# Query units in alternating batch order, and attend matmuls of two units in the two column halves of TensorE

## The edit

Query unit v is batch v % 2 and column block v // 2, where it was batch v // 4 and block v % 4. `attend` runs four times in a pair in place of eight: once for each column block, with its eight matmuls alternating between the two batches, and so between the two column halves; it waits for both units of the block. `combine` for both batches runs at rounds 76 and 77 in place of 69 and 86; the waits on bank B1 are changed to the new order, and the first query transpose waits for both parts of `mt`. ScalarE's copy into `eqt` waits for the attend of the block before, and some rounds of the table are shifted.

```diff
--- before.py
+++ after.py
@@ -56,9 +56,9 @@
         "weights_b": [23, 24, 24, 24], "fold": [101, 101, 105, 107, 109, 111, 114, 116], "x_turn": [6], "qkv": [13],
         "qk_turn": [15], "scores": [27, 31, 33, 37], "prob_turn": [33, 37, 41, 45], "values": [41, 50],
         "project": [54, 57], "c_turn": [22], "keys": [41, 45, 49, 53, 57, 62, 65, 69],
-        "keys_turn": [48, 49, 53, 57, 62, 65, 69, 73], "context": [52, 61, 68, 75], "combine": [69, 86],
+        "keys_turn": [48, 49, 53, 57, 62, 65, 69, 73], "context": [52, 61, 68, 75], "combine": [76, 77],
         "queries": [73, 77, 79, 85, 89, 93, 97, 101], "queries_turn": [79, 85, 89, 93, 97, 101, 105, 109],
-        "attend": [83, 87, 94, 100, 100, 104, 108, 112], "o_var": [117], "o_spread": [128], "x2_turn": [141],
+        "attend": [88, 98, 106, 113], "o_var": [118], "o_spread": [128], "x2_turn": [141],
         "logits": [143], "hidden": [151, 155], "hidden_turn": [163, 171], "shared": [176, 179, 191, 195],
         "routing": [193],
     },
@@ -67,7 +67,7 @@
         "fold": [104, 104, 107, 108, 110, 113, 116, 118], "x_turn": [10], "qkv": [13], "qk_turn": [18],
         "scores": [27, 31, 33, 37], "prob_sum": [31, 33, 37, 41], "residual_a": [61], "finish_a": [67],
         "c_split": [17], "c_turn": [23], "keys": [41, 44, 49, 53, 57, 62, 65, 69],
-        "keys_turn": [48, 53, 53, 57, 62, 65, 69, 73], "combined": [72, 86],
+        "keys_turn": [48, 53, 53, 57, 62, 65, 69, 73], "combined": [76, 78],
         "queries": [73, 77, 79, 85, 89, 93, 97, 101], "query_sum": [76, 79, 83, 89, 93, 97, 99, 105], "o_var": [117],
         "residual_b": [126], "finish_b": [137], "x2_turn": [142], "logits": [145], "ffn_sum": [204],
         "ffn_norm": [211], "residual_c": [214], "finish_c": [217], "query_sub": [73, 77, 79, 85, 89, 93, 97, 101],
@@ -82,7 +82,7 @@
         "finish_a": [65], "c_split": [14], "c_turn": [21], "keys": [41, 45, 49, 53, 57, 62, 65, 69],
         "keys_turn": [45, 49, 53, 57, 62, 65, 69, 73], "context": [51, 59, 67, 75],
         "queries": [73, 77, 79, 85, 89, 93, 97, 101], "queries_turn": [79, 85, 89, 93, 95, 101, 106, 109],
-        "o_bias": [111], "x2_turn": [141], "hidden": [151, 154], "hidden_turn": [162, 172], "ffn_sum": [201],
+        "o_bias": [113], "x2_turn": [141], "hidden": [151, 154], "hidden_turn": [162, 172], "ffn_sum": [201],
         "store": [251],
     },
     "pool": {
@@ -524,8 +524,6 @@
                 k_exp.wait(pe, p, u + 1)
                 if u == 0:
                     eqt_done.wait(pe, p, 0)
-                elif u == 7:
-                    mt_done.wait(pe, p, 1)
                 else:
                     ekt_done.wait(pe, p, u)
                 turn(B1, ek[:, u % 2, :]).then_inc(kt_ps.sem, 1)
@@ -546,9 +544,9 @@
             def combine(p, b):
                 t_done.wait(pe, p, b + 1)
                 if b == 0:
-                    ekt_done.wait(pe, p, 7)
+                    ekt_done.wait(pe, p, 8)
                 else:
-                    eqt_done.wait(pe, p, 2)
+                    mt_done.wait(pe, p, 1)
                 for h in range(XH):
                     cols = slice(h * XD, (h + 1) * XD)
                     ins = pe.matmul(B1[h % 2 * XD:(h % 2 + 1) * XD, h // 2 * SEQ:(h // 2 + 1) * SEQ],
@@ -556,7 +554,7 @@
                 ins.then_inc(m_ps.sem, 1)
 
             def queries(p, v):
-                b, n = divmod(v, KC)
+                n, b = divmod(v, 2)
                 if v == 0:
                     xs_h.wait(pe, p, 2)
                     xs_l.wait(pe, p, 2)
@@ -570,22 +568,23 @@
             def queries_turn(p, v):
                 q_nrm.wait(pe, p, v + 1)
                 if v == 0:
-                    ekt_done.wait(pe, p, 8)
-                elif v == 2:
                     mt_done.wait(pe, p, 2)
                 else:
                     eqt_done.wait(pe, p, v)
                 turn(B1, eq[:, v % 2, :]).then_inc(eqt_ps.sem, 1)
 
-            def attend(p, v):
-                b, n = divmod(v, KC)
-                eqt_done.wait(pe, p, v + 1)
-                if v == 0:
+            def attend(p, n):
+
+                eqt_done.wait(pe, p, 2 * n + 2)
+                if n == 0:
                     t_done.wait(pe, p, 2)
-                mt_done.wait(pe, p, b + 1)
-                product(B2[b * SEQ:(b + 1) * SEQ, n * P:(n + 1) * P],
-                        [(mt[:, b, blk, :], eqt[:, v % 2, blk * P:(blk + 1) * P]) for blk in range(KC)],
-                        True, True).then_inc(o_ps.sem, 1)
+                    mt_done.wait(pe, p, 2)
+                for blk in range(KC):
+                    for b in range(2):
+                        ins = pe.matmul(B2[b * SEQ:(b + 1) * SEQ, n * P:(n + 1) * P], mt[:, b, blk, :],
+                                        eqt[:, b, blk * P:(blk + 1) * P],
+                                        start=blk == 0, stop=blk == KC - 1)
+                ins.then_inc(o_ps.sem, 2)
 
             def o_var(p):
 
@@ -657,8 +656,8 @@
                     weights_b(part)
                 for part in once(due, "fold"):
                     fold(part)
-                for p, v in due("attend"):
-                    attend(p, v)
+                for p, n in due("attend"):
+                    attend(p, n)
                 for p, u in due("context"):
                     context(p, u)
                 for p, v in due("queries_turn"):
@@ -1177,10 +1176,7 @@
 
             def query_turned(p, v):
                 eqt_ps.wait(act, p, v + 1)
-                if v < 2:
-                    o_ps.wait(act, p, 0)
-                else:
-                    o_ps.wait(act, p, v - 1)
+                o_ps.wait(act, p, v // 2 * 2)
                 copy(eqt[:, v % 2, :], B1[:]).then_inc(eqt_done.sem, 1)
 
             def output_square(p):
```

## The program it belongs to

```python
q = einsum('oc,bcn->bon', Wq, x)                 # c = 64 positions, n = 512
kv = einsum('oc,bcn->bon', Wkv, context); k, v = split(kv)
q = softmax(split_heads(q), axis=-2) * scale     # 8 heads x 64
k = softmax(split_heads(k), axis=-1)
ctx = einsum('bhdn,bhen->bhde', k, v)
out = einsum('bhde,bhdn->bhen', ctx, q)
out = einsum('oc,bcn->bon', Wout, out) + b_out
out = (out - mean) * rsqrt(var + 1e-5) * g       # mean, var over the 64 channels
```

## The kernel as it stood

| what | value |
|---|---|
| median time of three runs | 691.36 us |
| span of the profiled execution | 685.8 us |
| TensorE matmul busy (share of span), instructions | 583.4 us (85%), 3720 |
| TensorE weight load busy | 437.7 us (64%), 3720 |
| VectorE / ScalarE / GpSimd busy | 439.7 / 304.6 / 190.2 us |
| chain that ended last | PE 57%, DVE 18%, issue 11%, ACT 7%, POOL 5% |
| attend matmuls, whole span (L362, bank<-eqt,mt) | x512, 65.8 us |
| ScalarE copy of a turned query unit (L1032, eqt) | x65, 594 ns |
| VectorE subtraction that makes a low part (L714, ekt_lo) | x64, 690 ns |
| VectorE scaling that writes mt (L874) | x16, 424 ns |
| GpSimd normalization of a query unit (L1309) | x64, 1047 ns |

### One profiled run, no edit

The page is one execution under the profiler, slowest core; times in us unless marked ns, Lnnn a source line. Parts: engine busy times, 40 slices in busy tenths (PEclk is TensorE's granted clock), DMA queues, the critical chain, the costliest instruction groups (busy, mean ns, idle before and its releaser), DMA issues.

```text
span 685.8 us, 10417 instructions
## 1 busy us (share of the span) xinstructions
PE 583.4 (85%) x3720; PEld 437.7 (64%) x3720; DVE 439.7 (64%) x921; ACT 304.6 (44%) x592; POOL 190.2 (28%) x205
## 2 busy tenths in 40 slices
PE   2756779969999899989996999989998999979874
PEld 2544567547876677667764877667766786657552
DVE  2565686468746796579844696478936994667222
ACT  3354455544454445444542445444554545434110
POOL 0120043003421164015600064015510452124131
PEclk9998999999999999999999799999999999989998
DMA  8702100010000000100000000000001000000000
GB/s 239 278 0 77 32 1 1 1 32 1 1 1 16 18 1 0 32 16 1 1 18 18 18 1 1 32 16 1 1 2 46 1 0 2 16 1 1 15 17 15
DMA packets 12026, 16.66 MB, mean 24 GB/s; under 512 B 4736, under 2 KB 5632, under 8 KB 11968
## 3 DMA queue, kind: packets, MB, share of 16 engines
q1 hardware_dynamic: 8656, 9.89, 4.5%
q10 hardware_dynamic: 3312, 6.03, 3.0%
HBM read 13.82 MB, written 2.10 MB: 23 GB/s over the span
## 4 chain that ended last, share of the span: by engine, by line
PE 57%; DVE 18%; issue 11%; ACT 7%; POOL 5%; DMA 1%; SPq 0%; POOLq 0%; ACTq 0%; DVEq 0%
PE bank L362 41%; PE bank L371 10%; DVE cs L714 2%; DVE ekt_lo L714 2%; DVE eq L892 1%; POOL eq L1309 1%; POOL prob L1302 1%; PE bank L554 1%; ACT ekt_hi L1032 1%; DVE qsum L897 1%; POOL cw L1327 1%; PE bank L487 1%; DVE qmax L883 1%; DMA cw<-in_L_attn_Wq 1%; DVE xs L714 1%
## 5 line engine op out<-in xcount | busy, mean ns | idle before, releaser
L1309 POOL TENSOR_TENSOR eq<-eq,qrec 128x512 f32<-128x512 f32 x64 | 67.0, 1047 | 179.8 <-DVE qrec L901 179.8
L714 DVE TENSOR_TENSOR ekt_lo<-bank,ekt_hi 128x512 fp32r<-128x512 f32 x64 | 44.2, 690 | 80.8 <-ACT ekt_hi L1032 77.3
L1176 ACT ACTIVATE eq<-eq 128x512 f32<-128x512 f32 x64 | 40.4, 631 | 116.0 <-DVE eq L892 116.0
L1161 ACT ACTIVATE ek<-bank,kneg 128x512 f32<-128x512 f32 x64 | 43.9, 687 | 72.3 <-DVE kneg L855 72.3
L362 PE MATMUL bank<-eqt,mt 128*64 128x128 f32 x512 | 65.8, 282 | 4.0 <-ACT eqt L1032 4.0
L855 DVE TENSOR_REDUCE kneg<-bank 128x1 f32<-128x512 f32 x64 | 43.8, 684 | 31.2 <-PE bank L362 31.1
L1032 ACT ACTIVATE ekt_hi<-bank 128x512 fp32r<-128x512 f32 x64 | 38.0, 594 | 57.5 <-PE bank L371 57.5
L362 PEld LDWEIGHTS bank<-eqt,mt 128*64 128x64 f32 x512 | 52.6, 139 | 14.3 <-ACT eqt L1032 6.7
L362 PE MATMUL bank<-down_sb,cw 128*128 128x512 f32 x128 | 60.6, 599 | 0.7 <-ACT cw L1032 0.7
L1282 POOL TENSOR_TENSOR rstd<-var_eps,minus_half 128x1 f32<-128x1 f32 x32 | 19.6, 612 | 144.7 <-DVE var_eps L728 144.7
L362 PE MATMUL bank<-ekt_hi,ct 128*128 128x256 f32 x128 | 43.1, 367 | 15.8 <-DVE ekt_lo L714 15.8
(11 more groups left out here) (167 smaller groups left out, 1450.8 us busy)
## 6 DMA issues: line engine op xcount, KB each, us to landing
c_in<-in_ctx ACTq DMA_DIRECT2D x8, 256.0 KB, 2.8
down_sb<-in_L_ffn_down_w SPq DMA_DIRECT2D x1, 2048.0 KB, 9.7
cw<-in_L_ffn_up_w SPq DMA_DIRECT2D x1, 2048.0 KB, 15.1
out<-cw ACTq DMA_DIRECT2D x8, 256.0 KB, 2.0
x_in<-in_x ACTq DMA_DIRECT2D x7, 256.0 KB, 2.7
cw<-in_L_attn_Wq SPq DMA_DIRECT2D x1, 1024.0 KB, 7.5
wo_sb<-in_L_attn_Wo SPq DMA_DIRECT2D x1, 1024.0 KB, 11.1
cw<-in_L_ffn_fc_w SPq DMA_DIRECT2D x2, 512.0 KB, 5.0
```

What stands on the lines that cost most here:

```text
L714: return dve.tensor_tensor(o, whole, f32(hi), ALU.subtract)
L1161: act.activation(ek[:, u % 2, :], B0[:], ACT.Exp, bias=kneg[:, u:u + 1], accum_out=ksum[:, u:u + 1]).then_inc(k_exp.sem, 1)
L1176: act.activation(eq[:, v % 2, :], eq[:, v % 2, :], ACT.Exp).then_inc(q_exp.sem, 1)
L1309: pool.tensor_tensor(w, w, qrec[:, v, :, None].broadcast_to([P, XH, XD]), ALU.mult)\
```

## Timing with the edit

Change in run time: +6.9%.

The kernel takes 737.39 us (median of four runs, 734.41 to 739.88) against 690.75 us before (four runs, the three of the 691.36 us above among them): the ratio is 1.069, 95% interval 1.064 to 1.074. It is slower by 46.6 us.

A forecast was written before the change was run, and what follows sets the result against it. TensorE was taken to bound the steady part. Per pair -3.3 - 1.4 + 1.6 + 1.7, taken as about -1.4 to -2.4 us, gave 10 to 17 us over seven pairs: 678 us, range 666 to 689.

The forecast's parts named there:

- the wait that the later combine was to lose: Combine matmuls on TensorE: coming later, they lose their wait for the last key units, saving 1.4 us a pair.
- ScalarE's held copy: ScalarE's copy of the fifth turned unit waits for an attend, with the next softmax behind it: costs 1.7 us a pair.
- the saving of the attend matmuls: Attend matmuls on TensorE: alternating halves, 126 to 75 ns each, 8.1 to 4.8 us a pair, saving 3.3 us.
- TensorE bounds: Steady part: matmuls busy 64.72 and 65.42 us of 70 us, so work taken out shortens the time unless waits replace it.
- the new wait for the scaled context product: First query transpose on TensorE waits for both scaled context products, the second behind VectorE's query split: costs 1.6 us a pair.
- strongest way to the other side: Held ScalarE copy delays each softmax round by some 5 us a pair, not 1.7, giving 700 us; chance of slower 0.11.

## Looking back

### Why the prediction was wrong

The forecast was 678 us, in a range of 666 to 689 us, against 691.36 us before; the kernel took 737.39 us. Two terms of its sum failed: the wait that the later combine was to lose, and the price of ScalarE's held copy. Both were priced without the clock.

**The main cause.** The change made two moves in the schedule that cost more than the attend matmuls save. First, ScalarE's copy of the fifth turned query unit now waits for an attend that TensorE reaches only after transposes and scores; in the pair that was looked at ScalarE stands 4.86 us, and the self attention's exponential stands behind it though it needs nothing from that attend. VectorE waits for the exponential, GpSimd for VectorE, and TensorE 2.64 us for GpSimd, and the 6.2 us of matmuls behind that wait ran at a granted clock of 0.50. With that attend issued two rounds earlier and nothing else altered, the kernel took 699.91 us, 35 to 37 us less (by the ratios to the kernel before, and by the medians). Second, the first combine (the product of key context and output weights for the first batch) left the stretch in which TensorE waits for the last key units. In the same pair idle gaps of 1.11 and 1.36 us became 2.00 and 1.38 us, and the clock fell to its lower level, 0.51 granted, for 12.6 us of matmuls behind them. With that combine alone put back, the kernel took 710.34 us, 24 to 27 us less. With both undone it took 678.17 us, ratio 0.983 to the kernel before.

The terms as measured account for the outcome, by an estimate over seven pairs: -3.7 us a pair for the attend matmuls, +3.5 to 3.9 for the combine, +1.3 for the new wait and +5.0 to 5.4 for the copy make 6.1 to 6.9 us a pair, 43 to 48 us in all; the kernel is 46.6 us slower.

**Right: the saving of the attend matmuls.** 126 ns a record were to become 75 and became 69, 29.3 us of busy time in all. "TensorEngine Tiling (Array Packing)" of the Trainium skill says under Key Properties that different tiles can load weights and multiply in parallel, and under Theoretical Speedup it gives up to 2x for a dimension of at most 64; the traces agree, with 126 to 69 ns, 1.8x.

**Right in mechanism: TensorE bounds.** With both moves undone, alternating the halves in place of running one after the other took 15.6 us off the attend matmuls' busy time and 13.3 us off the kernel's (678.17 against 691.45 us).

**Right: the new wait for the scaled context product.** The first query transpose now waits for both batches' product of key context and output weights, which VectorE has to scale first. This wait was put at 1.6 us a pair and measured 9.1 us in seven waits, 1.3 us each.

**Wrong in size: the held copy.** ScalarE's copy of the fifth turned query unit, held by the second attend, was put at "I estimate 1.7 us" a pair. The time from the fourth copy to the fifth grew by 6.87 - 2.65 = 4.2 us in the pair looked at, and the 35 to 37 us that the earlier attend gave back are 5 us a pair over seven pairs. The prediction's own strongest way to the other side named 5 us a pair from this copy, and 700 us; the rest of the way to 737 us is the combine. The estimate looked at how long one softmax round is delayed. It did not count that the engines run in order, so that VectorE stands behind the late exponential and GpSimd's product of the next query unit comes late as well (it waited 5.04 us for VectorE), nor that the matmuls behind the resulting 2.64 us of idle run at half speed. When that attend alone was issued earlier, the span lost 19.0 us of TensorE's idle time and 17.8 us of its busy time.

**Wrong in sign: the combine.** The prediction let the combine matmuls come later and "lose their wait" for the last key units, a gain of 1.4 us a pair. Only the first batch's combine came later (round 76 in place of 69); the second came nine rounds earlier. The wait did not belong to the combine: the last key units were late whoever asked for them, and the next instruction in TensorE's order, the last key transpose, waited in its place, 2.00 us where it had waited under 0.1 us before the change. Between 130 and 660 us TensorE's waits for key units are 27.4 us in all, where the kernel before has 21.2 us. The larger part of the cost is not the waiting but the clock behind it: with the first combine put back alone, TensorE's busy time fell by 28.6 us and its idle time did not fall.

**Missing: the clock.** The prediction read the granted clock of 0.98 to 1.00 in two 70 us stretches and priced every matmul at the full level. The kernel before was not at that level everywhere: it had 0.90 from 340 to 410 us, and in a finer view 0.77 from 228.5 to 235.8 us, right behind those key waits. So the change acted on a place where the clock fell already. That the clock and not something else slowed these matmuls is shown by adding work: thirteen matmuls a pair, put into the idle, made the kernel 19 to 22 us faster and the stretch from one combine to the next 6.02 us in place of 10.59 us, at a clock of 1.00 in place of 0.51. "TensorE: Matmul & The Clock Gate" of the Trainium skill, Part 1, says that the clock has two levels, that the lower one is the default and that activity releases it; the traces agree, with 0.50 to 0.51 behind idle time and 1.00 where it was filled. By that rule a change that lengthens an idle stretch can pay twice, for the idle and for the clock behind it.

**What stays open.** Which gaps bring the clock down was not found. Neither the longest gap nor their sum decides it alone: in two pairs of the kernel before, the same matmuls with the same gaps of 1.04 and 1.23 us were followed by a granted clock of 1.00 in one (301.3 to 308.0 us) and 0.79 in the other (456.1 to 464.1 us). With the second attend issued earlier, gaps of 2.00 and 1.38 us were followed by 0.50 in one pair, and gaps of 1.92 and 1.10 us in the next by 0.81; there the clock fell as well but came back sooner.

### What to carry to other kernels

Before work is taken out of a gap or a wait, ask what stands next in the engine's order: if that needs the same late result, the wait stays and grows, and the clock may fall behind the longer gap. An in-order engine that serves two chains must not stand on a wait of one of them; give every new wait the round at which its releaser is really issued, and look at what stands behind it. And sum a saving on TensorE only with the granted clock of the short stretch beside it, since an average over a pair's whole period hides a few microseconds at half speed.

### What the runs showed of the hardware that was not expected

Two idle gaps of 2.00 and 1.38 us, with about 1.1 us of work between them, were followed by 12.6 us at a granted clock of 0.51, although TensorE was busy all through them. The matmuls from one combine to the next cost 10.59 us there and 6.02 us at full clock, with the gaps filled: the loss of 4.6 us was larger than the idle of 3.4 us itself. The same gaps need not give the same clock: 1.04 and 1.23 us were followed by 1.00 in one pair and 0.79 in another pair of one execution. And two column halves overlap partly even when not alternated: eight records on one half followed by eight on the other took 1.58 us, against 1.04 us for eight on one half alone and 1.09 us for sixteen alternating.
